# GNN node pass: ScalarE writes the biases of layers two and three into PSUM instead of bias products on TensorE

**Profiler page.** How to read it: one execution, slowest core, us unless ns; L and a number is a source line. 1 busy time by engine, 2 the same in 40 slices (tenths; PEclk the granted TensorE clock), 3 DMA queues, 4 the chain that set the end, 5 groups by cost and what they waited for, 6 DMA issues and landing times. The chain is left out here.

```text
span 3921.2 us, 89642 instructions
## 1 busy us (share of the span) xinstructions
PE 3465.0 (88%) x24452; PEld 3189.9 (81%) x24452; DVE 2802.2 (71%) x8607; ACT 2251.3 (57%) x4527; POOL 2572.5 (66%) x2713
## 2 busy tenths in 40 slices
PE   4999999999999699989989886106999999999998
PEld 3999899999999687879977665005999999999997
DVE  3888999999988688878879897663444444444454
ACT  2777677677777566755547666003555555555554
POOL 4887577777878787756657666775555555555555
PEclk7999999999999899999999999557999999999999
DMA  5988788888656488978878787561111111111110
GB/s 97 210 210 237 260 284 297 272 292 279 229 203 216 135 266 259 267 236 267 267 217 259 234 241 216 159 183 57 49 47 45 43 43 46 47 47 43 39 33 19
DMA packets 511161, 671.24 MB, mean 171 GB/s; under 512 B 99135, under 2 KB 341686, under 8 KB 510654
## 3 DMA queue, kind: packets, MB, share of 16 engines
q1 hardware_dynamic: 412946, 493.39, 39.9%
q0 software_dynamic: 93456, 173.60, 15.8%
q10 hardware_dynamic: 4400, 0.05, 0.1%
HBM read 322.17 MB, written 356.87 MB: 173 GB/s over the span
## 5 line engine op out<-in xcount | busy, mean ns | idle before, releaser
L1802 DVE TENSOR_TENSOR hid_lo<-hid,hid_hi 128x512 fp32r<-128x512 f32 x416 | 287.7, 692 | 585.8 <-ACT hid_hi L1763 585.8
L396 PE MATMUL bank<-w_hi,xt_lo 128*128 128x256 f32 x2352 | 664.1, 282 | 0.0
L395 PE MATMUL bank<-w_lo,xt_hi 128*128 128x256 f32 x2352 | 662.8, 282 | 0.0
L394 PE MATMUL bank<-w_hi,xt_hi 128*128 128x256 f32 x2352 | 662.4, 282 | 0.0
L1759 ACT ACTIVATE hid<-bank,fb_col 128x512 f32<-128x512 f32 x416 | 287.0, 690 | 553.1 <-PE bank L1699 553.0
L1016 POOL DMA_INDIRECT msg<-rows,got_src x392 | 376.7, 961 | 192.1 <-PE bank L1074 118.7
L637 ACT ACTIVATE xt_hi<-bank 128x512 fp32r<-128x512 f32 x588 | 310.4, 599 | 290.3 <-PE bank L589 288.1
L1713 PE MATMUL bank<-f_hi,hid_hi 128*128 128x256 f32 x1664 | 473.2, 284 | 0.0
L1716 PE MATMUL bank<-f_lo,hid_hi 128*128 128x256 f32 x1664 | 470.9, 283 | 0.0
L1715 PE MATMUL bank<-f_hi,hid_lo 128*128 128x256 f32 x1664 | 470.6, 283 | 0.0
L395 PEld LDWEIGHTS bank<-w_lo,xt_hi 128*128 128x128 f32 x2352 | 446.4, 190 | 26.4
(11 more groups left out here) (312 smaller groups left out, 10587.3 us busy)
## 6 DMA issues: line engine op xcount, KB each, us to landing
rows<-hid SPq DMA_DIRECT2D x392, 256.0 KB
rows<-n SPq DMA_DIRECT2D x196, 256.0 KB
rows<-eo SPq DMA_DIRECT2D x392, 128.0 KB
own<-rows SPq DMA_DIRECT2D x392, 128.0 KB
xin<-in_x_dram SPq DMA_DIRECT2D x195, 256.0 KB, 3.3
out_dram<-xin SPq DMA_DIRECT2D x195, 256.0 KB, 4.0
x_dst<-xd SPq DMA_DIRECT2D x98, 256.0 KB
own<-x_dst SPq DMA_DIRECT2D x196, 128.0 KB
```

The lines of the kernel that those rows point to most:

```text
L394: nc.tensor.matmul(out_ps, hi(k), whi(k), start=False, stop=False, skip_group_check=True)
L395: nc.tensor.matmul(out_ps, hi(k), wlo(k), start=False, stop=False, skip_group_check=True)
L396: last = nc.tensor.matmul(out_ps, lo(k), whi(k), start=False, stop=(k == KC - 1), skip_group_check=True)
L1802: v_.tensor_tensor(hid_lo[:, f % 4, :], hid[:, f % 2, :], hid_hi[:, f % 4, :].bitcast(F32), ALU.subtract).then_inc(hl_done, 1)
```

**Timings so far.**

| what | value |
|---|---|
| time, median of 3 (lowest to highest) | 3923.98 us (3921.62 to 3925.28) |
| the profiled execution | 3923.05 us, span 3921.2 us |
| TensorE busy over the span | 3465.0 us (88%) |
| VectorE busy | 2802.2 us (71%) |
| ScalarE busy | 2251.3 us (57%) |
| GpSimd busy | 2572.5 us (66%) |

**Task.**

```python
def _gcn_layer(x, src, dst, norm, W, b, n_nodes):
    h = x @ W
    msg = h[src] * norm[:, None]
    out = jax.ops.segment_sum(msg, dst, num_segments=n_nodes)
    return out + b
...
x = _gcn_layer(x_piece, src, dst, norm, W1, b1, n_nodes)
x = jax.nn.gelu(x)
x = _gcn_layer(x, src, dst, norm, W2, b2, n_nodes)
x = jax.nn.gelu(x)
x = _gcn_layer(x, src, dst, norm, W3, b3, n_nodes)
```

**Change tried.** ScalarE gets two more stages per turn. `lay_bias(l)` copies a row of biases, broadcast to all partitions and to both rows, into the PSUM bank of layer 1 or 2 (counted from 0) once the bank has been read. TensorE leaves out the bias products of these two layers and waits for `laid_done[l]` instead. One product per bank before the loop opens it. The two bias rows are loaded once into `w_in`, which is free by then, by two transfers that ScalarE issues after `w_split` has reached 6. `lay_bias(2)` stands between `normalise` and `gelu(0)` in ScalarE's list, `lay_bias(1)` last.

```diff
@@ tensor
                 pe.wait_ge(s_bias, 2)
+                for l in (1, 2):
+                    last = t_.matmul(pM[l][:, :], two_ones[:, :], bias_mix[:, l, :], start=True, stop=True)
+                last.then_inc(opened, 1)
...
                         pe.wait_ge(xl_done[l], v.n + 1)
-                        at_least(pe, h_done[l] if l < 2 else x2_done, v.n)
-                        t_.matmul(pM[l][:, :], two_ones[:, :], bias_mix[:, l, :], start=True, stop=False, skip_group_check=True)
+                        if l == 0:
+                            at_least(pe, h_done[l], v.n)
+                            t_.matmul(pM[l][:, :], two_ones[:, :], bias_mix[:, l, :], start=True, stop=False,
+                                      skip_group_check=True)
+                        else:
+                            pe.wait_ge(laid_done[l], v.n + 1)
@@ scalar
                 nc.scalar.preload_act_table(ACT.Gelu_apprx_tanh)
+                act.wait_ge(w_split, 6)
+                for s, b in enumerate((b2, b3)):
+                    nc.scalar.dma_start(bias_row[:, s * D:(s + 1) * D],
+                                        b.rearrange("(o n) -> o n", o=1).to_broadcast([P, D])).then_inc(row_got, 16)
...
+                def lay_bias(l):
+
+                    read = (None, h_done[1], x2_done)[l]
+
+                    def stage(v):
+                        if isinstance(v.n, int) and v.n == 0:
+                            act.wait_ge(row_got, 32)
+                            act.wait_ge(opened, 1)
+                        at_least(act, read, v.n)
+                        nc.scalar.activation(pM[l][:, :].rearrange("p (s d) -> p s d", s=2),
+                                             bias_row[:, (l - 1) * D:l * D].rearrange("p (o d) -> p o d", o=1).to_broadcast([P, 2, D]),
+                                             ACT.Copy).then_inc(laid_done[l], 1)
+                    return stage
...
-                stages = [(high(0), 3), (high(1), 5), (high(2), 7), (normalise, 2), (gelu(0), 4), (finish, 12), (gelu(1), 6)]
+                stages = [(high(0), 3), (high(1), 5), (high(2), 7), (normalise, 2), (lay_bias(2), 8), (gelu(0), 4), (finish, 12), (gelu(1), 6), (lay_bias(1), 5)]
```

More of the change, by code:

```diff
@@ L331, in gnn_ffn @@
         xd = ring("xd", [P, 7, 2, D])
+        bias_row = w_in[:, :, :].rearrange("p k n -> p (k n)")
         raw_dst = ring("raw_dst", [P, 2 * U, 6])
@@ L363, in gnn_ffn @@
             "n_ld", "n_step", "n_turned", "n_root", "n_ready", "n_st"))
+        laid_done, opened = [None, *sems("laid_done", 2)], sem("opened")
+        row_got = sem("row_got")
         n_line, xs_done, xc_done = (sem(k) for k in ("n_line", "xs_done", "xc_done"))
```

**After the run.** Run time went down by 0.65%.

The kernel got faster, by half of what was forecast:

| | before | after |
|---|---|---|
| time, median (lowest to highest), 4 runs each | 3922.80 us (3919.29 to 3925.28) | 3897.32 us (3893.64 to 3900.61) |
| ratio after / before, 95% interval | | 0.9935 (0.9918 to 0.9953) |
| the profiled execution, its span | 3923.05 us, 3921.2 us | 3893.64 us, 3891.8 us |
| TensorE busy | 3465.0 us | 3400.1 us |
| ScalarE busy | 2251.3 us | 2441.9 us |

The account below looks back on a forecast made before the run. TensorE was taken to limit the 6.40 us node-pass turn, the next limit being 6.1 to 6.2 us with edge statistics, near 6.0 without. Saving about 59 us over 196 turns, less 9 us for waits, gave 3874 us, range 3840 to 3915.

Parts of the forecast that it names:

- the price of a bias product: TensorE's stream in the node pass: each bias product holds the next product up for 0.24 us; two go per turn.
- ScalarE can take the work: Node pass: two copies of 512 columns add 1.2 us a turn; ScalarE's turn with waits becomes 6.0 to 6.1 us.
- the danger named: lay_bias(2) waits 0.8 us for VectorE's residual every turn: ScalarE's turn 7.0 us, total 4042 us; held unlikely.
- VectorE's own turn: Node pass: VectorE's own work is 6.1 us a turn beside the edge statistics, 5.5 us elsewhere, from busy shares.
- the sum: Node pass, 196 turns: savings of about 59 us, less 9 us for engines waiting for each other, giving 3874 us.
- the division into turns: Node pass: 0.25 us saved on 98 turns with edge statistics, 0.35 us on the other 98, about 59 us.
- mutual waits: Node pass: 9 us taken off the gain for turns in which three nearly full engines wait for each other.

**Why the prediction was half right.**

The forecast was 3874 us, 50 us faster, with a range of 3840 to 3915 us. The measured 3897.32 us lies in it, on the right side, and the gain is half.

**Main cause of the outcome.** TensorE no longer runs two of its three bias products per turn, and where TensorE set the turn this shortens it, from 6.26 us to 5.77 to 5.79 us at best, 0.24 us for each product. But TensorE set the turn with room below it in only half of the 196 turns. In 56 of them, where VectorE also makes the edge statistics in a hardware loop, VectorE's chain of 6.39 us set the turn, before and after. In the first 49, where GpSimd also issues four scatters a turn (indirect transfers that note each node's last edge), GpSimd's chain of 6.14 us stood just below TensorE's 6.26 us, so that of 0.49 us a turn only 0.12 could be had. With the edge statistics on VectorE cut to 16 of 256 columns in both kernels, the change was worth 46.8 us instead of 25.5. With two of GpSimd's four scatters per turn moved out of the first 49 turns in both kernels (one execution each), it was worth 16.6 us there instead of 5.3.

**Right: the price of a bias product.** It was read as 0.24 us from the gap to the next product. The undisturbed turns say the same: (6.26 - 5.77) / 2 = 0.245 us.

**Right: ScalarE can take the work.** Its two copies were put at 1.2 us a turn together. Each measured 0.60 us, and its list stayed off the path: with copies and bias products both left out the kernel took 3894.78 us, as good as the 3897.32 us with them. Its turn was put too high, though, at 6.0 to 6.1 us: with both copies in its list, blocks followed each other every 5.77 us in 13 turns near the end of the pass.

**Right: the danger named does not bite.** The prediction gave 4042 us for the case in which ScalarE waits the whole 0.8 us for the residual in every turn. The wait is there, 0.70 us in the turn shown and 34.3 us in 49 waits between 600 and 1000 us, and TensorE waits 17.6 us for the copies in the same stretch. Both are slack: with the copies and the two bias products taken away the turns there stayed at 6.36 to 6.43 us.

**Wrong: VectorE's own turn.** The prediction took VectorE's own work as its busy share times the turn, 190.10 / 200 x 6.4 = 6.1 us, and so left 0.3 us between it and TensorE. VectorE's timeline in the kernel before, in the same hardware loop, shows that there is no such gap to close:

```profile
642.80 0.38 DVE L778 BATCH_NORM_AGGREGATE mv<-stats 128x2 f32<-128x6 f32 x4
643.33 0.19 DVE L783 TENSOR_SCALAR veps<-mv 128x4 f32 x1
643.48 0.16 DVE L788 SCALAR_TENSOR_TENSOR shift_all<-mv,rs_all 128x4 f32 x1
643.64 0.17 DVE L790 TENSOR_SCALAR one_rs<-rs_all  x1
643.78 0.49 DVE L797 SCALAR_TENSOR_TENSOR junk<-xin,mv,wr_row 128x256 f32<-128x256 f32 x1
...
644.60 0.75 DVE L809 BATCH_NORM_STATS2 raw_dst<-xd 128x6 f32<-128x256 f32 x2
645.26 0.68 DVE L753 TENSOR_TENSOR xin<-bank,xin 128x512 f32<-128x512 f32 x1
```

No line carries a wait for another engine. The idle time lies between VectorE's own short instructions, which by the program wait for each other's results: 0.15 us between the end of the aggregate (643.18) and the next start. These gaps are part of its turn. The changed kernel has the same list at the same spacing (from the aggregate to the residual 2.46 us before; 645.43 - 642.92 = 2.51 us after). A busy share of 95% was a full engine, and 6.39 us its turn. With less work in that list (the statistics over 16 columns) the turn fell to 6.20 to 6.27 us in the kernel before and to 5.89 to 5.94 us in the changed one. The two chains, 6.39 us of VectorE and 6.26 us of TensorE, looked like one limit of 6.40 us, because the prediction measured TensorE's turn at 802 to 808 us, where VectorE held it; from 643.92 to 650.18 us, in the same loop, it was 6.26 us.

The Trainium skill, in "Perfetto Trace Analysis", section "Identifying the Most-Contended Engine", warns that the matmul busy share is not a good measure of how close TensorE is to its limit, and the trace agrees: TensorE was busy for 50.00 of 50 us from 810 to 860 us in the kernel before, where VectorE set the turn. For VectorE, ScalarE and GpSimd it takes the occupancy percentage as a fair measure and calls the engine with the highest one the most contended. That fits VectorE in the turns with the looped edge statistics, whose 95% was the highest of the three. It does not fit the first turns of the changed kernel: from 110 to 340 us GpSimd was busy for 188.63 of 230 us (82%), less than ScalarE (213.69) and VectorE (199.97), and set the turn. There the measurement decides.

**Wrong: GpSimd was not in the sum.** The prediction says nothing of it; its rows show it busy for 156 to 161 of 200 us. Its turn in the first 49 is one power and four scatters, 6.14 us from start to start with no wait for another engine. At the end of the pass it is four gathers, and the changed kernel's turn there is 6.03 to 6.04 us; with copies and bias products left out it is 6.02 to 6.03 us.

**Wrong: the division into turns.** The sum counted 0.25 us on 98 turns and 0.35 us on 98. Measured were nothing on 56, 5.3 us on the first 49 (about 0.1 us each), and 7.8 + 8.2 + 6.4 = 22.4 us on the other 90 (0.25 us each, pauses included). The edge statistics run in two kinds of turns: 56 of them, in a hardware loop, gave nothing at 6.39 us, and the unrolled ones went from 6.26 to 5.93 us. The 9 us that the sum took off for mutual waits had no row behind it; without them the forecast gain would have been 59 us, further still from the 25.5.

**Half of the change measured the same.** With ScalarE laying only the second layer's bias, the kernel took 3894.92 us. After one product less TensorE's turn is 6.01 us, within 0.1 us of the next limits in most turns. By the steady turns the second copy should be worth about 5 us; pauses at the ends of hardware loops took as much in the traces.

**Open.** Around the end of the hardware loop with the edge statistics, seven turns took 6.49 us each in the kernel before and 6.89 us in the changed one, which is 2.8 of the 3.2 us by which those 56 turns got longer. In the other runs they took 6.54 and 6.76 us with all bias products, 6.48 us with one copy, 6.75 us with no bias and 6.58 and 6.89 us with both copies. A later pause between two hardware loops took 10.20 to 10.48 us in the three traces of kernels with both copies, 10.12 us in that of the kernel before and 8.33 to 8.73 us in the four others. Whether the change has a part in either stays open; one trace per kernel cannot settle it.

**What to carry to other kernels.**

In a pipeline of engines that run fixed lists, take each engine's turn from start to start of its own list and look for the wait that ends it; if no line waits for another engine, that is the engine's full turn, whatever its busy share says. Do this in each stretch of the program, because side work moves from engine to engine: here the next engine stood 0.12 us below TensorE in the first 49 turns and above it in 56 others, and only in the remaining half did most of the saving count. Take the turn on each engine and not on one alone, and over many turns: the pipeline's slack let VectorE's residuals run at 6.14 us for 28 turns while TensorE took 6.26, and TensorE at 6.26 us for 18 turns while the residuals took 6.38. When the next limit is that close, test half of the change first.

**What the runs showed of the hardware.**

The same short VectorE instructions are issued further apart in a hardware loop than in unrolled code. In the unrolled code of the changed kernel:

```profile
472.76 0.38 DVE L806 BATCH_NORM_AGGREGATE mv<-stats 128x2 f32<-128x6 f32 x4
473.17 0.17 DVE L811 TENSOR_SCALAR veps<-mv 128x4 f32<-128x4 f32 x1
473.25 0.15 DVE L816 SCALAR_TENSOR_TENSOR shift_all<-mv,rs_all 128x4 f32<-128x4 f32 x1
473.32 0.16 DVE L818 TENSOR_SCALAR one_rs<-rs_all 128x2 f32<-128x2 f32 x1
473.39 0.48 DVE L825 SCALAR_TENSOR_TENSOR junk<-xin,mv,wr_row 128x256 f32<-128x256 f32 x1
```

and in its loop:

```profile
642.92 0.38 DVE L806 BATCH_NORM_AGGREGATE mv<-stats 128x2 f32<-128x6 f32 x4
643.45 0.21 DVE L811 TENSOR_SCALAR veps<-mv 128x4 f32 x1
643.60 0.16 DVE L816 SCALAR_TENSOR_TENSOR shift_all<-mv,rs_all 128x4 f32 x1
643.75 0.17 DVE L818 TENSOR_SCALAR one_rs<-rs_all  x1
643.88 0.55 DVE L825 SCALAR_TENSOR_TENSOR junk<-xin,mv,wr_row 128x256 f32<-128x256 f32 x1
...
645.43 0.67 DVE L781 TENSOR_TENSOR xin<-bank,xin 128x512 f32<-128x512 f32 x1
```

From aggregate to `junk` it is 0.63 us in one and 0.96 us in the other, for the same work; the whole turn is 5.93 and 6.39 us. The address of `veps` and its neighbours is a constant in the first and comes from the loop's register in the second. That this is the reason is argued from the code; no run tried it by itself. `bn_stats` over 256 columns takes 0.33 us from start to start and over 16 columns 0.085 us (a pair ends 0.75 us and 0.25 us after its start).
